# Packed offset convolutions, a one-dimensional F(4,3) for the 3x3 convolution, and a ring of eight in a four-layer convolution kernel

## What was changed

Offset convolutions: the three rows dy of a tap column are packed in 96 output channels (32 for each dy), so a tile takes 3 columns x 2 blocks x 3 products = 18 matmuls where it took 36. ScalarE puts the three shares where their rows belong, and a small matmul with `pick` adds them up. Only tiles 0 and 1 are convolved ahead of a gather loop, the others inside its first tile; coefficients are computed in batches of 1, 3 and 4 tiles. The frame `hp` becomes a plane without borders, the table is transposed straight from it (no copies on GpSimd), and in layer 0 between the tiles of stage A. The first gather loop has a ring of 8; its loads and stores of x are issued in four parts.

The 3x3 convolution is F(4,3) along the columns: `hp` is kept in four column phases, six transformed products (j) over half an image (g) make 12 units, each 2 blocks x 3 dy x 2 blocks x 3 products = 36 matmuls of 512 columns. VectorE makes the transformed weights and inputs and adds the outputs up, ScalarE makes the rounded parts. Unit 0 stands ahead of the last tile's tail of C0. The 1x1 stage follows as a loop of its own, conv3 of a tile and then conv1 of the tile before, with 10 split places for x instead of 6.

```diff
+DX = 3
+QUAD = 32
+M3 = DX * QUAD
+NTT = 4
+BATCHES = ((0, 1), (1, 3), (4, 4))
...
+PLACES = {"C0": [n % 8 for n in range(NSAMPLE)],
+          "C2": [n % 8 for n in range(UNITS)]
+          + [(*range(RING), 12, 13)[n % 8] for n in range(NSAMPLE - UNITS)]}
...
+        phases = [hp_all[:, i:i + KB * 4 * FR * (WC + 1)].rearrange("p (c b y w) -> p c b y w", c=KB, b=4, y=FR)
+                  for i in range(3)]
+        GROWS = H // WG + 2
+        WJ = (1, 2, 3, 4, 0, 5)
+        W_ORDER = [(0, 0), (1, 0), (0, 1), (1, 1)] + [(q, g) for q in range(2, len(WJ)) for g in range(WG)]
+        W_UNITS = len(W_ORDER)
+        W_BANKS = (0, 6, 2, 4, 0, 2, 6, 4, 0, 2, 6, 4)
+        USIZE = DX * KB * CB
+        VSIZE = KB * GROWS * WC
+        TSIZE = KB * FR * WC
...
+        ring = [view(arena, i * 4 * CB, 4, CB) for i in range(RING)] \
+            + [view(hqflat, i * 4 * CB, 4, CB) for i in range(NTT)] \
+            + [view(hqflat, W3LOW + KB * CIN + i * 4 * CB, 4, CB) for i in range(2)] \
+            + [view(hpflat, i * 4 * CB, 4, CB) for i in range(6)]
...
+            def load_spread():
+                for t in range(2, NT):
+                    sp.wait_ge(sem("C0_c1"), (t - 1) * 2)
+                    sp.wait_ge(sem(f"x_st{t % 2}"), t // 2 * 64)
+                    for p in range(PARTS["C0"]):
+                        sp.wait_ge(sem("C_cmb"), t * UNITS + 8 * p + 40)
+                        load_part(t, p)
...
-            def windows(name, frame):
-                for t0 in pairs(NT):
-                    for u in range(2):
-                        if name == "B2":
-                            pool.wait_ge(sem("N1_ok"), t0 + (u + 1))
-                        pool.wait_ge(sem(name + "_tr"), t0 + u + 1)
-                        for c in range(KB):
-                            last = nc.gpsimd.tensor_copy(rows(win[:, u, c, :]), inner(frame, c, t0 + u))
-                        last.then_inc(sem(name + "_win"), 1)
...
-            def turn_table(name, t, u):
-                pe.wait_ge(sem(name + "_win"), t + 1)
-                pe.wait_ge(sem(name + "_tev"), t + 1)
+            def turn_table(name, t):
+                bank = TABLE_BANKS[name][t % 2]
+                if name == "B0":
+                    pe.wait_ge(sem("A_ev"), 4 + 2 * (t + 1))
+                    if t:
+                        pe.wait_ge(sem("B_tev"), t)
...
-            def offset_conv(name, n, t, u, ks=range(TAPS)):
-                bank = OFFSET_BANKS[name](t)[0]
-                w = woff_parts(n)
-                if ks[0] == 0:
-                    pe.wait_ge(sem("B_ws"), (3 if name == "B0" else 6))
-                    pe.wait_ge(sem(name + "_sp"), t * 2 + 2)
-                for k in ks:
...
+            def offset_conv(name, t):
+                bank = offset_banks(t)[0]
+                out = ps[0:M3, bank, :].rearrange("p (y x) -> p y x", x=W)
+                if t == 0:
+                    pe.wait_ge(sem("B_ws"), 4 if name == "B0" else 8)
+                pe.wait_ge(sem(name[0] + "_sp"), past(name, "sp") + 2 * t + 2)
+                if t:
+                    pe.wait_ge(sem(name[0] + "_pv"), past(name, "pv") + t)
...
-                        first, last = k == 0 and c == 0, k == TAPS - 1 and c == KB - 1
-                        x_high, x_low = (window(part, c, k) for part in split_b[name][u])
...
-                        if not last:
-                            pe.matmul(ps[0:2 * n, bank, :], w[:, k, c, :], x_high, start=first, stop=False)
-                        pe.matmul(ps[0:n, bank, :], w[:, k, c, 0:n], x_low, start=False, stop=False)
-                        if last:
-                            pe.matmul(ps[0:2 * n, bank, :], w[:, k, c, :], x_high, start=False, stop=True)\
-                                .then_inc(sem(name + "_cm"), 1)
...
+                for i, dx in enumerate((1, 0, 2)):
...
+                        x_high, x_low = (part[c][:, :, dx:dx + W] for part in hsplit[t % 2])
+                        mm = product3(out, woffs_r[:, dx, c, :], wofflow[:, dx, c, :], x_high, x_low,
+                                      i == 0 and c == 0, i == DX - 1 and c == KB - 1)
+                mm.then_inc(sem(name[0] + "_cm"), 1)
...
+            def later_offsets(name, n, k):
+                if k < 6:
+                    offset_conv(name, k + 2)
+                if 1 <= k < 6:
+                    turn_offsets(name, n, k)
+                elif k == 6:
+                    turn_offsets(name, n, 6)
+                    turn_offsets(name, n, 7)
...
+                winograd_unit(0)
...
+            def winograd_unit(n):
+                q = W_ORDER[n][0]
+                pe.wait_ge(sem("W_us"), q + 1)
+                pe.wait_ge(sem("W_vs"), n + 1)
+                if n == 2:
+                    pe.wait_ge(sem("C0_h"), 2 * NT + 2)
+                if n in (4, 5, 8, 9):
+                    pe.wait_ge(sem("W_c"), {4: 1, 5: 2, 8: 3, 9: 4}[n])
+                elif n in (6, 7, 10, 11):
+                    pe.wait_ge(sem("W_o"), {6: 1, 7: 2, 10: 3, 11: 4}[n])
+                high, low = (part[n % 2][:, :, :, :].rearrange("p c y x -> p c (y x)") for part in (v_high, v_low))
+                for m in range(KB):
+                    o = slice(m * P, (m + 1) * P)
+                    for dy in range(DX):
+                        px = slice(dy * WC, dy * WC + TP)
+                        for c in range(KB):
+                            mm = product3(ps[:, W_BANKS[n] + m, :], u_high[u_place(q)][:, dy, c, o], u_low[u_place(q)][:, dy, c, o],
+                                          high[:, c, px], low[:, c, px], dy == 0 and c == 0, dy == DX - 1 and c == KB - 1)
+                    mm.then_inc(sem("W_mm"), 1)
...
-                pe.wait_ge(sem("D_mid"), t * 2 + 2)
-                pe.wait_ge(sem("D_sp"), t * 2 + 2)
-                for k in range(TAPS):
-                    pe.wait_ge(sem("D_ws"), (3 * k + 3))
-                    for c in range(KB):
-                        for m in range(KB):
-                            o = slice(m * P, (m + 1) * P)
-                            mm = product3(ps[:, 4 + m, :], w2s_r[:, k, c, o], w2low[:, k, c, o],
-                                          window(split_d[u][0], c, k), window(split_d[u][1], c, k),
-                                          k == 0 and c == 0, k == TAPS - 1 and c == KB - 1)
-                mm.then_inc(sem("D_mm"), 2)
+                pe.wait_ge(sem("w3_ws"), 3 * KI + 3)
+                pe.wait_ge(sem("D_ml"), t + 1)
+                for m in range(KI):
+                    pe.wait_ge(sem("D_rs"), t * KI + (m + 5))
+                    conv3_split("D", t, m, m % 4)
                 if prev:
                     conv1_d(t - 1, 1 - u)
-                pe.wait_ge(sem("w3_ws"), 2 * 3 * KI)
-                pe.wait_ge(sem("D_ml"), t + 1)
-                for m in range(KI):
...
+            for t in range(NT):
+                conv1_a(t, t % 2)
+                if t == 0:
+                    pe.wait_ge(sem("s_const"), 16 * N_CONST)
+                else:
+                    turn_table("B0", t - 1)
+            offset_conv("B0", 0)
+            turn_table("B0", NT - 1)
+            offset_conv("B0", 1)
+            before_loop("B0", NOFF[0])
...
+            for n in range(1, W_UNITS):
+                winograd_unit(n)
...
+            def mid_d(t):
+                act.wait_ge(sem("W_o"), 7 if t < NT // 2 else 8)
+                act.wait_ge(sem("D_c3"), t * KI + 8)
+                for m in range(KB):
+                    src = sums_w[:, m, :, t * P:(t + 1) * P].rearrange("p b n -> p n b")
+                    for dst in (mid[:, m, :], spare_r[:, m, :]):
+                        last = nc.scalar.activation(dst.rearrange("p (n b) -> p n b", b=4), src, ACT.Relu,
+                                                    bias=sbias("L1_2", m)[1], scale=der[:, 24 + m:25 + m])
+                    last.then_inc(sem("D_mid"), 1)
...
+            def later_offsets(name, n, k):
+                if k < 6:
+                    split_plane(name, k + 2)
+                if k in (5, 8):
+                    batch = 1 if k == 5 else 2
+                    offsets_turned(name, n, batch)
+                    for part in range(2):
+                        coefficients(name, batch, part)
...
+                weights_full(0)
+                input_full(0)
+                weights_low(0)
+                input_low(0)
                 mid_low("C0", t - 1)
-                residual("C0", t - 1, 1, x_blocks(1), (2, 3))
+                tail(*range(KI))
+                weights_full(1)
+                weights_low(1)
+                input_full(1)
+                input_low(1)
+                weights_full(2)
+                weights_low(2)
+                input_full(2)
+                input_low(2)
...
+            def weights_full(q):
+                j, full = WJ[q], u_full[u_place(q)]
+                if q == 0:
+                    dve.wait_ge(sem("L_wld"), 16 * DX)
+                elif q == 1:
```

(194 more changed lines are left out.)

842 lines of the change are left out of this document (483 added, 359 removed).

## The program it belongs to

```python
# x: (2, 1024, 64, 64) float32. Every layer: 1x1 (1024->256), a middle, 1x1 (256->1024), + x, relu
# layer 0
out = relu(bn(conv1x1(x, w1)))
offset = conv3x3(out, w_off, b_off)                 # 18 channels
out = relu(bn(deform_conv3x3(out, offset, w2)))     # 9 taps, bilinear, 4 corners each
x = relu(bn(conv1x1(out, w3)) + x)
# layer 1
out1 = relu(_conv(x, w1) * scale1 + bias1)
out2 = relu(_conv(out1, w2, ((1, 1), (1, 1))) * scale2 + bias2)   # plain 3x3, 256->256
x = relu(_conv(out2, w3) * scale3 + bias3 + x)
# layer 2: modulated deformable, with group norms
out = relu(group_norm(conv(x, w1)))
om = conv(out, w_off, pad=1) + b_off                # 27 channels: offsets and a mask
sampled = bilinear_sample(out, py, px) * sigmoid(om[:, 18:])
out = relu(group_norm(einsum(sampled, w2)))
x = relu(group_norm(conv(out, w3)) + x)
# layer 3: 1x1, local 3x3 self attention over 32 heads, 1x1, + x, relu
```

## Where the time went without the edit

| | |
|---|---|
| Runs | 2169.4, 2229.83, 2280.24 us |
| Profiled execution, span of the slowest core | 2179.0 us (cores 2136.2 to 2179.0 us) |
| PE busy | 1839.6 us, 84% |
| DVE busy | 1229.9 us, 56% |
| ACT busy | 782.1 us, 36% |
| POOL busy | 793.0 us, 36% |
| HBM | 374.40 MB read, 55.99 MB written, 198 GB/s over the span |

### Profiler output for the unedited kernel

The page is one execution under the profiler, slowest core; times in us unless marked ns, Lnnn a source line. Parts: engine busy times, 40 slices in busy tenths (PEclk is TensorE's granted clock), DMA queues, the critical chain, the costliest instruction groups (busy, mean ns, idle before and its releaser), DMA issues. The chain is left out here.

```text
span 2179.0 us, 20442 instructions; the slowest of 8 cores (2136.2 to 2179.0 us)
## 1 busy us (share of the span) xinstructions
PE 1839.6 (84%) x6857; PEld 1153.7 (53%) x6857; DVE 1229.9 (56%) x2834; ACT 782.1 (36%) x1459; POOL 793.0 (36%) x676
## 2 busy tenths in 40 slices
PE   6999688889988888899999974877788777779986
PEld 5854344544544444588777853434344443367643
DVE  4456676665665673544322243767777767664284
ACT  3410344443444443033222342433343334442234
POOL 0021564554554551000000012675766766610043
PEclk9999799987899999999999987898899899889998
DMA  7682779888889885422222257867688779820002
GB/s 214 217 244 73 247 260 302 292 286 287 290 273 309 267 277 178 154 77 78 78 78 78 77 202 200 306 237 256 232 293 277 250 254 313 282 92 20 1 1 77
DMA packets 153797, 431.75 MB, mean 198 GB/s; under 512 B 16466, under 2 KB 33619, under 8 KB 152413
## 3 DMA queue, kind: packets, MB, share of 16 engines
q0 software_dynamic: 84096, 306.75, 42.3%
q1 hardware_dynamic: 48303, 84.48, 12.3%
q10 hardware_dynamic: 21294, 39.22, 4.8%
HBM read 374.40 MB, written 55.99 MB: 198 GB/s over the span
## 5 line engine op out<-in xcount | busy, mean ns | idle before, releaser
L523 POOL DMA_INDIRECT arena<-tab,idxw x504 | 630.6, 1251 | 492.6 <-DVE arena L1508 374.5
L1508 DVE SCALAR_TENSOR_TENSOR arena<-arena,coefw 128x256 f32<-128x256 f32 x1512 | 618.0, 479 | 338.4 <-ACT arena L1119 270.4
L669 PE MATMUL ps<-arena,w2s 128*128 128x512 f32 x1152 | 586.7, 657 | 9.7 <-issue 4.9
L1119 ACT ACTIVATE arena<-arena,coefw 128x256 f32<-128x256 f32 x504 | 250.2, 507 | 640.3 <-DMA arena<-tab,idxw 487.4
L650 PE MATMUL ps<-ident,arena 128*128 128x128 f32 x1152 | 180.5, 308 | 237.8 <-DVE arena L1508 205.2
L669 PEld LDWEIGHTS ps<-arena,w2s 128*128 128x128 f32 x1152 | 235.8, 216 | 259.9 <-issue 252.8
L650 PEld LDWEIGHTS ps<-ident,arena 128*128 128x128 f32 x1152 | 147.4, 157 | 317.7 <-DVE arena L1508 233.9
L570 POOL TENSOR_TENSOR gnt<-gnt,half 128x2 f32<-128x2 f32 (+1 forms) x3 | 3.1, 1028 | 520.6 <-DVE gnt L1759 520.6
L595 PE MATMUL ps<-arena_rounded 128*128 128x512 f32 x416 | 167.4, 402 | 0.0
L1102 ACT ACTIVATE arena<-ps 128x512 f32<-128x512 f32 x288 | 153.8, 584 | 30.2 <-PE ps L650 25.9
L1531 DVE TENSOR_TENSOR hq_rounded<-xbuf,hq_rounded 128x512 fp32r<-128x512 f32 x64 | 41.9, 686 | 171.0 <-ACT xbuf L1138 171.0
(11 more groups left out here) (266 smaller groups left out, 2504.8 us busy)
## 6 DMA issues: line engine op xcount, KB each, us to landing
x<-xbuf ACTq DMA_DIRECT2D x16, 2048.0 KB, 6.9
xbuf<-in_x SPq DMA_DIRECT2D x15, 2048.0 KB, 9.9
tab<-arena SPq DMA_DIRECT2D x64, 256.0 KB, 4.3
xbuf<-x SPq DMA_DIRECT2D x8, 2048.0 KB, 8.7
arena<-tab,idxw POOLq DMA_INDIRECT x504
w2s<-in_w SPq DMA_DIRECT2D x3, 2304.0 KB, 8.5
w3s<-in_w SPq DMA_DIRECT2D x4, 1024.0 KB, 8.3
out<-xbuf ACTq DMA_DIRECT2D x2, 1792.0 KB, 6.2
```

The costliest lines, as they stand in the source:

```text
L523: nc.gpsimd.indirect_dma_start(out=ring[name][place].rearrange("p a b -> p (a b)"), out_offset=None, in_=tab_rows, in_offset=bass.Indirect ...
L669: mm = pe.matmul(ps[:, 4 + m, :], w2s[:, k, c, m * P:(m + 1) * P], sampT[:, (u * TAPS + k) % 2, c, :], start=(k == 0 and c == 0), stop=(k ...
L1119: nc.scalar.activation(samp[:, (u * TAPS + k) % 2, s, :], ring[name][place][:, 0, :], ACT.Copy, scale=coefw[:, u, 0, s * TAPS + k:s * TAPS ...
L1508: nc.vector.scalar_tensor_tensor(dst, ring[name][(t * UNITS + n) % len(ring[name])][:, j, :], coefw[:, u, j, s * TAPS + k:s * TAPS + k + 1 ...
```

## A guess before measuring

PE was taken to bound the 3x3 stage and almost the first gather loop, with waits between stages. Gains 88 + 50 + 15 + 35 + 25, about 213 us, from 2169 to 2230, gave 1970 us predicted, range 1885 to 2060.

## Measured

The kernel now needs 9.2% less time.

The changed kernel took 1979.23 us, the median of six runs (1970.0 to 2023.04), beside 2183.86 us for the kernel before (2169.4 to 2280.24, six runs). The ratio is 0.9077, with a 95% interval of 0.9038 to 0.9117: 9.2% faster. The six runs of the kernel before include the three that were known when the forecast was made. Forecast were 1970 us and 1885 to 2060. Some runs of each of these kernels are slower, with a lower granted clock on some of the cores, so the runs of the experiments are told as the fastest of each, to be set beside 1970.0 us, the fastest of the changed kernel.

The account below looks back on a forecast made before the run.

Parts of the forecast that it names:

- The 3x3 stage: 3x3 convolution: 432 matmuls (102 us) instead of 864 (204 us), less about 15 us for handovers; gain 85 to 90 us.
- The first passage: Stretch ahead of the first gather loop: gathers in full flow some 60 us earlier, less 10 us given back; gain 50 us.
- The second passage: At the second table, ahead of the second gather loop: 15 us of gain expected.
- The first loop: First gather loop: almost bound by PE, busy 401.52 of 450 us; gain 5 us a tile, 35 us in all.
- The ring: Ring of 8 in the first gather loop: alone it would give 11 us a tile; half taken, 5 us.
- The second loop: Second gather loop: sheds offset matmuls on all but one tile, gain 25 us.

## Review

### Why the prediction was right

The kernel was forecast at 1970 us and took 1979.23, with 213 us of gain worked out and 203 us found. The main cause of the gain is the 3x3 convolution's count of matmuls: the stretch with the 3x3 and the 1x1 stage fell from 458.7 to 369.3 us, 89 of the 203 us, and with the units' 36 matmuls issued twice, 864 as in the direct form, it took 448.2 us again, 10 short of the direct form's stretch. The second cause is the passage ahead of the first gather loop, 69 us at the loop's seventh gather.

**The 3x3 stage, right.** The forecast took 102 us off TensorE (432 matmuls at 0.236 us) and gave 15 back to VectorE's transforms and handovers: 85 to 90 us. Measured were 89. TensorE was idle 22 of the 200 us around the units, so VectorE and ScalarE hold it up a little and do not set it: twice the matmuls made the stretch 79 us longer at nearly the same VectorE time. The 1x1 loop ran at 160.00 of 160 us busy, with its transfers under it, as said.

**The first passage, right, with its price.** Forecast were 60 us earlier and 10 us given back by the fuller first tile. The gathers were in flow 69 us earlier. Tiles 0 and 1 of the loop took 82 and 84 us against 74 in the steady part, so about 18 us went back: 51 us net against 50. Rebuilding the passage with the table behind stage A (the first 1x1), all convolutions of layer 0 ahead and 36 matmuls a tile cost 53 us at the end of the first loop (42 us in all), but up to the second tile's indices that passage was 22 us longer than the old one (294.9 against 273 us), so the old one's price is likely below that. With the convolutions of both layers put back ahead of their loops the kernel took 17 us more. With the table alone put back behind stage A the seventh gather came 21 us later and the kernel took no longer (1964.58 against 1970.0 us); the loop behind it took 15 us less, of which some 10 can be that loop's own variation.

**The second passage, right.** 15 us forecast, 11.7 found.

**The first loop, right in the gain of a tile, wrong in what bounds it.** The ring was given 5 us a tile, since TensorE was busy 401.52 of 450 us and was taken as almost the limit. Steady tiles went from 81 to 74 us. With the ring put back to six places they took 80 us and the loop 45 us more, at a DMA share of 0.87 instead of 0.96 and a clock of 0.95 instead of 0.96. Places bound the old loop. The new one moves 302 to 308 GB/s at a DMA share of 0.95 to 0.96 and lies near the limit of its DMA engines. The Trainium skill, "HBM Reference", Specifications, gives a core about 358 GB/s when both cores of a pair stream; the steady loop's 308 GB/s on this gather traffic stay under that, and no run here reaches it over a whole loop. The loop as a whole gained only 14 us, because the first two tiles pay in it for the passage.

**The second loop, the step that failed.** "The second loop sheds offset matmuls on all but one tile: 25 us" came out at 19 us in this pair of executions (13 to 23 against four others that leave this loop as changed), but not by that mechanism, and its nearness is luck. The 25 us answer to 108 matmuls fewer at 0.236 us: 36 in each of tiles 0 to 5 before, 108 in tile 0 now. By that price a steady tile would shed 36 matmuls and at most 8.5 us, which is close to the 9 to 11 us that tiles 2 to 5 fell, from 68 to 71 us to 59 to 60. But tile 6 of the kernel before carried no offset convolution, took 70.6 us all the same, and fell to 61.3. And with some 7 us of stand-ins for VectorE's side work (splitting, offsets, coefficients) put back into five tiles of the changed kernel, and no matmuls, tiles 2 to 6 took 66 to 68 us and the loop 36 to 41 us more (cores 0 to 3). So VectorE's side work in every tile, which the forecast put at nothing, is enough to account for nearly the whole fall; what the matmuls added to it was not measured apart. The first tile paid: it grew from 59.6 to 83.0 us, 6 us more than 72 matmuls at 0.236 us.

### What to carry to other kernels

Cut a stage by what fills it: where TensorE is dense, a fast convolution's saved matmuls come back nearly one for one (89 of 102 us here), as long as the other engines' transforms fit beneath (130 us of VectorE in 200 us here). In a gather loop look for places and for holes in the DMA row before blaming a busy engine, and keep side work out of every tile: gathered in one tile, together with its matmuls, it cost 23 us once, spread over the tiles it cost 8 to 9 us in each. Work that moves from a passage into the first tile of a loop is partly paid for there, so count both stretches.

### What the runs showed of the hardware

A gather issued from GpSimd takes 0.94 us, but 7.55 us (7.15 in the changed kernel's code) when it falls beside an unbroken run of VectorE operations with two inputs in SBUF, and there it ends 0.81 us after that run; meanwhile the DMA share falls to 0.00. In the second loop of the kernel before, every core had 4 to 10 such issues of 7 us and more, in the changed kernel 1 to 4, and with the stand-ins on VectorE 4 to 8. They come behind a pause of VectorE for other work: at 1751 to 1753 us it computed coefficients, GpSimd waited 5.75 us for a place, and then VectorE ran 24 operations without a gap. The Trainium skill, "SBUF — State Buffer", section "Who interferes with whom", says that such a VectorE instruction and a GpSimd instruction that reads SBUF exclude each other over a shared port. The traces agree in the timing, 1754.12 to 1764.52 us for both together; that one issue waits through some 17 separate operations (from 1756.97 to 1763.71 us at 0.40 us each), and not for one of them, is what these rows add. That the port is the cause is taken from the timing and from the gather's indices lying in SBUF (idxw in the rows); no run varied the operations' inputs.

Not every run of VectorE holds a gather to its end. Smaller times of this kind come in steps of 2.40, 4.78 and 7.15 us in the changed kernel's code, near the 2.46, 4.83 and 7.21 us of 6, 12 and 18 weighted sums, and on core 1 of the changed kernel one issue ended inside a run of 24:

```profile
1511.43 7.21 DVE L1790 SCALAR_TENSOR_TENSOR arena<-arena,coefw 128x256 f32<-128x256 f32 x18 [3.61 <-issue]
...
1514.68 2.41 POOL L640 DMA_INDIRECT arena<-tab,idxw  x1 [4.08 <-DVE arena L1790]
...
1518.65 2.46 DVE L1790 SCALAR_TENSOR_TENSOR arena<-hp,coefw,arena 128x256 f32<-128x256 f32 x6
```

What decides how many operations an issue waits through is open.
